# Order of the two projections in four mixtures of experts

### Which function is being tuned?

```python
# mixture 0: 16 experts + 1 shared, hidden 128      mixture 1: 8 + 1, hidden 128
act = silu(x @ Wu[e] + bu) * (x @ Wg[e] + bg) * w_full[:, e];  y += act @ Wd[e]; y += w_full @ bd
# mixture 2: 16 experts, hidden 384 for each of the two halves
h = x @ mlp1_w[e].T + mlp1_b
a = min(glu, 7) * sigmoid(1.702 * min(glu, 7)) * (clip(lin, -7, 7) + 1)
y += comb[:, e] * (a @ mlp2_w[e].T + mlp2_b[e])
# mixture 3: 8 experts, hidden 768
mid = relu(x @ W1[e].T + b1[e]);  out += w[:, e] * (mid @ W2[e].T + b2[e])
```

### What was edited?

The narrow first projections of a unit come first, except in a mixture's first unit. A second projection stands ahead of a wide first projection, in mixture 0 for its units 3 and 4, in mixture 2 for units 3 to 13 and unit 2 as before, in mixture 3 for units 2 to 7. In mixture 2 the second projections of unit 12 are put off until after the first ones of unit 15, so that those of units 12 to 15 end the mixture; the last unit's activation by blocks of 68 columns is gone. The product with the experts' biases (L663) takes all 128 rows of `cwT`, zeroed once, where it took one for each expert.

```diff
+FIRST_BETWEEN, LAST_BETWEEN = (3, 3, LAG, LAG), (4, 2, 13, 7)
...
-        def by_blocks(L, u):
-
-            return MOE[L]["kind"] == "swiglu" and u == MOE[L]["units"] - 1
+        def put_off(L, u):
+
+            return L == 2 and u == MOE[L]["units"] - 2
...
-                    for i in range(n_up):
+                    wide, narrow = list(range(len(wu))), list(range(len(wu), n_up))
+                    order = narrow + wide if u else wide + narrow
+                    for at, i in enumerate(order):
                         j = i - len(wu)
+                        if j < 0:
+                            for k in range(i * n_down // len(wu), (i + 1) * n_down // len(wu)):
+                                down_step(v, k)
...
-                            pe.matmul(hid[:, i * T:(i + 1) * T], wu[i], xm[:, :], start=(i == 0), stop=False)
+                            last = pe.matmul(hid[:, i * T:(i + 1) * T], wu[i], xm[:, :], start=(at == 0),
+                                             stop=(at == n_up - 1))
...
-                        for k in range(i * n_down // n_up, (i + 1) * n_down // n_up):
-                            down_step(v, k)
...
-                    between = m["kind"] != "silu" and LAG <= u < units - 1
+                    between = FIRST_BETWEEN[L] <= u <= LAST_BETWEEN[L]
...
-                        pe.matmul(ps[0:T, G_BANK, 256:256 + D], cwT[0:m["n"], :], V[f"b2_{L}"][0:m["n"], :], start=True,
+                        pe.matmul(ps[0:T, G_BANK, 256:256 + D], cwT[:, :], V[f"b2_{L}"], start=True,
                                   stop=True).then_inc(b2_psum, 1)
                     if u >= LAG and not between:
-                        down(u - LAG)
+                        for v in (() if put_off(L, u) else (u - LAG - 1, u - LAG) if put_off(L, u - 1) else (u - LAG,)):
+                            down(v)
...
+            pool.memset(cwT[:, :], 0.0).then_inc(zeros_set, 1)
...
                         ts(gate[:, f, 0:w], gate[:, f, 0:w], 7.0, None, ALU.min).then_inc(gate_min, 1)
+                        if put_off(L, u - 1):
+                            weighed(u - LAG - 1)
...
-                    if u >= LAG and m["kind"] != "silu":
+                    if u >= LAG and m["kind"] != "silu" and not put_off(L, u):
                         weighed(u - LAG)
```

More of the change, by code:

```diff
@@ L274, in build_tower @@
         act_ready = sem("act_ready")
-        act_block = sem("act_block")
         y_psum, y_added = sem("y_psum"), sem("y_added")
@@ L599, in down_step @@
                     e, b = UNITS_OF[U]["es"][k // m["down"]], k % m["down"]
-                    if by_blocks(L, u) and k < m["down"] - 1:
-                        pe.wait_ge(act_block, k + 1)
-                    elif by_blocks(L, u) or k == 0:
+                    if k == 0:
                         pe.wait_ge(act_ready, U + 1)
@@ L639, in up @@
                         if j < 0:
-                            pe.matmul(hid[:, i * T:(i + 1) * T], wu[i], xm[:, :], start=(i == 0), stop=False)
-                        else:
-                            last = pe.matmul(pairs[:, :, j, :], wl[j], xlow[:, :, :], start=False, stop=(j == x["h"] - 1))
-                        if i == n_up - 1:
+                            last = pe.matmul(hid[:, i * T:(i + 1) * T], wu[i], xm[:, :], start=(at == 0),
+                                             stop=(at == n_up - 1))
+                        else:
+                            last = pe.matmul(pairs[:, :, j, :], wl[j], xlow[:, :, :], start=(at == 0),
+                                             stop=(at == n_up - 1))
+                        if at == n_up - 1:
                             last.then_inc(h_psum, 1)
-                        for k in range(i * n_down // n_up, (i + 1) * n_down // n_up):
-                            down_step(v, k)
                 transpose_x(n)
@@ L662, in mixture @@
                         pe.wait_ge(cwT_ready, biased + 1)
-                        pe.matmul(ps[0:T, G_BANK, 256:256 + D], cwT[0:m["n"], :], V[f"b2_{L}"][0:m["n"], :], start=True,
+                        pe.matmul(ps[0:T, G_BANK, 256:256 + D], cwT[:, :], V[f"b2_{L}"], start=True,
                                   stop=True).then_inc(b2_psum, 1)
                     if u >= LAG and not between:
-                        down(u - LAG)
+                        for v in (() if put_off(L, u) else (u - LAG - 1, u - LAG) if put_off(L, u - 1) else (u - LAG,)):
+                            down(v)
             tokens()
             pe.wait_ge(ones_set, 3)
-            pe.wait_ge(zeros_set, 4)
+            pe.wait_ge(zeros_set, 5)
             attention(0, 0)
@@ L810, in functions @@
                         act_(th[:, f, 0:w], hidden_psum(U, 0), ACT.Tanh, scale=0.5).then_inc(th_ready, 1)
[L811 to L821, removed]
                     elif m["kind"] == "swiglu":
@@ L856, in _ @@
             sc_.wait_ge(ones_set, 3)
-            sc_.wait_ge(zeros_set, 4)
+            sc_.wait_ge(zeros_set, 5)
             attention(0, 0)
@@ L1190, in activations @@
                     last.then_inc(act_ready, 1)
[L1192 to L1215, removed]
                 def weighed(u):
@@ L1245, in mixture @@
                         weighed(u - LAG)
-                    if u < m["units"] and by_blocks(L, u):
-                        activations_by_blocks(u)
-                    elif u < m["units"] and m["kind"] != "relu":
+                    if u < m["units"] and m["kind"] != "relu":
                         activations(u)
-                    if u >= LAG and m["kind"] != "silu":
+                    if u >= LAG and m["kind"] != "silu" and not put_off(L, u):
                         weighed(u - LAG)
@@ L1261, in _ @@
             link(dve.memset(largest[:, :, :], NEVER))
-            dve.wait_ge(zeros_set, 4)
+            dve.wait_ge(zeros_set, 5)
             dve.wait_ge(tok_psum, 1)
```

### What did one profiled run look like?

The page is one execution under the profiler, slowest core; times in us unless marked ns, Lnnn a source line. Parts: engine busy times, 40 slices in busy tenths (PEclk is TensorE's granted clock), DMA queues, the critical chain, the costliest instruction groups (busy, mean ns, idle before and its releaser), DMA issues.

```text
span 178.6 us, 3724 instructions; the slowest of 8 cores (177.9 to 178.6 us)
## 1 busy us (share of the span) xinstructions
PE 171.3 (96%) x1382; PEld 151.3 (85%) x1382; DVE 93.7 (52%) x365; ACT 66.8 (37%) x274; POOL 3.0 (2%) x11
## 2 busy tenths in 40 slices
PE   7899999999999999999999999999899999999993
PEld 4579899897679789789899999999588799899982
DVE  2067747569467866767446465556877620110011
ACT  3024228461221023128454747686212234434330
POOL 4000001000000000000000000000000000000000
PEclk9999999999999999999999999999999999999999
DMA  5999999999999999500289996999700000000000
GB/s 150 218 314 322 340 308 361 315 330 324 359 324 337 334 335 348 200 2 0 68 291 283 313 345 239 341 287 313 264 0 6 0 0 4 0 0 0 6 0 12
DMA packets 6138, 35.69 MB, mean 200 GB/s; under 512 B 676, under 2 KB 1128, under 8 KB 5096
## 3 DMA queue, kind: packets, MB, share of 16 engines
q1 hardware_dynamic: 6120, 35.45, 61.0%
HBM read 35.39 MB, written 0.05 MB: 198 GB/s over the span
## 4 chain that ended last, share of the span: by engine, by line
PE 84%; DVE 6%; DMA 4%; ACT 2%; issue 2%; SPq 0%; DVEq 0%; ACTq 0%
PE ps L640 22%; PE ps L607 20%; PE ps L643 13%; PE ps L374 10%; DMA p_tok<-p_tok_dram 4%; PE ps L369 3%; PE ps L565 2%; PE ps L438 2%; PE ps L461 2%; PE ps L481 2%; PE ps L412 1%; DVE h L1233 1%; DVE st L916 1%; PE ps L531 1%; PE ps L497 1%
## 5 line engine op out<-in xcount | busy, mean ns | idle before, releaser
L607 PE MATMUL ps<-ring,actT 128*68 128x192 f32 x244 | 53.0, 328 | 0.7 <-DVE actT L1188 0.3
L640 PEld LDWEIGHTS ps<-xm,ring 128*128 128x128 f32 x392 | 50.9, 191 | 1.8 <-issue 0.6
L640 PE MATMUL ps<-xm,ring 128*128 128x68 f32 x392 | 50.9, 268 | 0.0
L374 PE MATMUL ps<-filler 128*128 128x256 bf16 x233 | 31.4, 282 | 2.1 <-POOL filler L870 1.1
L607 PEld LDWEIGHTS ps<-ring,actT 128*68 128x68 f32 x244 | 29.1, 141 | 4.6 <-DVE actT L1188 1.1
L643 PE MATMUL ps<-xlow,ring 128*128 128x136 f32 x196 | 29.8, 284 | 0.0
L374 PEld LDWEIGHTS ps<-filler 128*128 128x128 bf16 x233 | 22.8, 102 | 7.1 <-DVE mv L917 2.4
L643 PEld LDWEIGHTS ps<-xlow,ring 128*128 128x128 f32 x196 | 26.5, 190 | 0.5
L794 ACT ACTIVATE gate<-ps,bias_of 128x68 f32<-128x68 f32 x62 | 15.2, 315 | 20.9 <-PE ps L643 20.8
L1233 DVE SCALAR_TENSOR_TENSOR h<-ps,cw,h 68x192 f32<-68x192 f32 x22 | 9.0, 409 | 25.8 <-PE ps L607 25.8
L833 ACT ACTIVATE actT<-ps,bias_of 128x68 f32<-128x68 f32 x48 | 10.9, 324 | 13.7 <-PE ps L643 13.7
(11 more groups left out here) (202 smaller groups left out, 165.2 us busy)
## 6 DMA issues: line engine op xcount, KB each, us to landing
ring<-W_dram SPq DMA_DIRECT2D x24, 864.0 KB, 24.7
ring<-W_dram SPq DMA_DIRECT2D x8, 1152.0 KB, 8.6
p_l<-p_l_dram SPq DMA_DIRECT2D x1, 955.0 KB, 10.2
p_l<-p_l_dram SPq DMA_DIRECT2D x1, 905.0 KB, 28.1
shared<-patches_dram SPq DMA_DIRECT2D x2, 390.0 KB, 4.6
p_l<-p_l_dram SPq DMA_DIRECT2D x1, 595.0 KB, 8.2
ring<-W_dram SPq DMA_DIRECT2D x1, 576.0 KB, 19.9
p_m<-p_m_dram SPq DMA_DIRECT2D x1, 368.0 KB, 8.9
```

The costliest lines, as they stand in the source:

```text
L374: pe.matmul(ps[:, bank, 0:256], filler[:, 0:128], filler[:, :], start=True, stop=True)
L607: last = pe.matmul(y_of(L, e), actT[:, U % ACT_BUFS, k * T:(k + 1) * T], wd[k], start=(b == 0), stop=(b == m["down"] - 1))
L640: pe.matmul(hid[:, i * T:(i + 1) * T], wu[i], xm[:, :], start=(i == 0), stop=False)
```

### What were the times without the change?

| | us |
|---|---|
| time before, median of 3 (180.23 to 180.77) | 180.35 |
| profiled execution, its own time | 180.41 |
| its span, slowest core (cores: 177.9 to 178.6) | 178.6 |
| TensorE busy, 96% of the span | 171.3 |
| VectorE busy, 52% | 93.7 |
| ScalarE busy, 37% | 66.8 |
| span from 9.34 to 78.46, layers 0 and 1 with the attention of layer 2 | 69.1 |
| first product of mixture 2 to first of mixture 3, 78.46 to 146.03 | 67.6 |

### What did the forecast say?

The prediction took TensorE to bound every mixture, its pieces following without waits. Savings from cheaper neighbours, the 128-row bias product and the third mixture's end summed to 3.2 us, giving 177.1 us, between 176.2 and 178.6.

### What happened to the run time?

New time over old: 0.985, so faster.

The changed kernel takes 177.51 us (median of 4 runs, 177.30 to 178.55), the kernel before 180.32 us (180.23 to 180.77). The ratio is 0.985, with a 95% interval of 0.981 to 0.989. The profiled execution took 177.3 us, its span on the slowest core, core 0 as before, is 175.5 us instead of 178.6; the cores' median span went from 178.3 to 174.95 us.

The account below looks back on a forecast made before the run.

Parts of the forecast that it names:

- the sum: All savings forecast for the first, third and fourth mixtures, added together: 3.2 us.
- bias term: Bias product with 128 rows, in three mixtures: about 0.3 us saved in each, perhaps not all, so 0.7 us.
- The terms as written: 0.25 and 0.27 fourth mixture, 0.6 third, 0.3 first, 0.3 units without second projections between, 0.7 bias product, 0.7 third mixture's end.
- narrow-first order: Units without second projections between lose one change from wide to narrow: 0.06 us each, some 0.3 in all.
- The unit prices: Each second projection behind a wide instruction hides about 0.05 us; narrow ones lose 0.06 us behind wide ones.
- The step that failed: All mixtures: TensorE bounds them without waits; for the first, 0.3 us gained from three second projections in each of two units.
- The discount: Bias product: about 0.3 us in each of three mixtures, perhaps not all, so counted as 0.7 us.
- The end of the third mixture: With unit 12 put off, second projections near 2.9 us cover the last activation, one add follows: 0.7 us gained.
- The rival: First mixture's earlier second projections and third's whole-width last activation wait for ScalarE and VectorE, ending at 181.5; slower: 0.03.

### Why was the prediction right, and where it was not?

The forecast was 177.1 us with a range of 176.2 to 178.6; the time is 177.51 us, 2.8 less than before, and the profiled span fell by 3.1, where the sum said 3.2. (The terms as written, 0.25, 0.27, 0.6, 0.3, 0.3, 0.7 and 0.7, make 3.1.) The sum fits better than its terms: one failed, and a larger bias term and a wait that was not in the sum made up for it. That the total came out so close is in part luck.

**The main cause of the outcome** is the order of the projections in the mixtures with one expert in a unit. A wide first projection has a weight load of 128 columns and only 68 columns to move. In a row two of its instructions take 0.215 us (1.29 for twelve), and their loads follow each other without a gap (1.42 us for twelve); behind a second projection, which moves 192 columns, two take 0.17 us. That it is the load that sets the price in a row is my reading of the traces; no run varied the width of a load. With the second projections moved from the wide to the narrow ones, and nothing else altered, the kernel took 179.61 us, and the mixtures with 16 and 8 large experts got 1.19 and 1.05 us longer. The order alone, without the other parts of the change, made the cores' median span 2.0 us shorter than before (178.3 to 176.3), of 3.2 in all. About 1.1 of it is second projections moved behind wide ones, by the prices below (twelve units at 0.05, five at 0.05, one at 0.25); the rest is left for the narrow-first order, with 0.2 for the wait described below.

**The unit prices were right.** The forecast read them from the chain before: 0.05 us for each second projection behind a wide one, 0.06 lost for narrow ones behind wide ones. A unit of the third mixture went from 2.91 to 2.86 us, one of the fourth from 3.79 to 3.74, and its last unit, which had nothing between, from 3.99 to 3.74.

**The step that failed: "TensorE bounds every mixture here: its pieces of the chain follow each other without waits."** In the first mixture it doesn't hold. The sum had 0.3 us there for second projections behind wide ones, 0.3 at most for the bias product and a little for the new order; measured is a loss of 0.05 us (18.46 to 18.51). The mixture ends when the activations of its last two units are done, and one of them starts when unit 4's first projections are over. Second projections put among these first projections make each product cheaper and that result later: it came 13.42 us after the mixture's start, against 13.18 in the kernel before and 12.73 in the changed kernel with the second projections behind. From there ScalarE and VectorE need 2.65 us. With only that part undone the mixture took 17.97 us, 0.54 less than in the changed kernel, and TensorE's waits for activations there fell from 1.0 to 0.3 us. So this part of the change is a loss. The sign was there: TensorE's wait of 0.3 us on the mixture's last activation stood in the chain before.

**What the sum left out** is the same error with the other sign. At the start of the third mixture TensorE was held up in the kernel before: its first second projection, three wide pairs into unit 2, started with the end of unit 0's activation and took 0.54 us instead of 0.33, and the chain ran through ScalarE and VectorE. With the narrow products in front, 0.75 us of work comes before that second projection instead of after it. With wide ones first everywhere, the third mixture took 0.86 us longer than in the changed kernel, and TensorE stood still there for 0.5 us, while its steady units kept 2.86 us. In the kernel before the wait had three wide pairs ahead of it instead of one, so less was to be gained: from the mixture's start to the end of unit 2's first and second projections 7.62 us before, 7.26 after, where the prices account for about 0.1 of the 0.36.

**The bias product was mis-sized.** The forecast gave it 0.7 us (0.3 in each of three mixtures, less a discount) for taking all 128 rows instead of 17, 16 and 8, and named the change in the number of rows as the reason. With the fewer rows alone put back, each of three mixtures took 0.34 us longer, 1.02 in all: 0.14 in the product (0.33 to 0.47) and 0.20 in what stands behind it. The reason holds for so few rows: with 8 of them 0.28 us pass in which no weights are loaded, with 128 the next load runs under the product. It does not hold for any change, as no gap stands behind a product on 96 rows or a transpose on 68. The discount was not warranted. The small number of rows breaks the overlap, not the length of a load: 0.19 us with 8 rows, 0.20 with 128. The Trainium skill, "TensorE: Matmul & The Clock Gate", section "LDWEIGHTS (loading the stationary operand)", says of the load's length that it goes by columns and not by rows; by that rule the trace agrees.

**The end of the third mixture was right**, mechanism and size: 0.7 us forecast for putting off one unit's second projections, 0.78 us between the two traces (9.21 to 8.43 from unit 14's first product to the last add), and 0.80 with the putting off alone undone. The last activation is covered by three units' second projections instead of two, and one add instead of three follows the last product. In the fourth mixture the last relu still fitted under one unit's second projections, as forecast: 24 instructions there run in 3.92 us without a wait, and the relu is ready at 170.16 us, 0.6 before its result is read.

**The rival**, waits in the first mixture and for the whole-width last activation of the third that cost more than all gains, had the first place right and the size wrong: the waits there cost about 0.5 us, and over 4 were needed to end at 181.5. The last activation of the third mixture was ready 0.4 us before it was needed; only with the putting off undone did TensorE wait for it, 0.6 us.

**The narrow-first order** did what the sum said of it, 0.05 to 0.06 us for each narrow block that no longer stands behind a wide one. With wide ones first everywhere the first mixture took 0.16 us longer, which is three such blocks, and the fourth 0.29, which is two of them and 0.18 in its first second projection (0.51 instead of 0.33 us).

What stays open is why a product on 8 rows breaks the overlap, and why the first product behind a wait takes about 0.2 us longer.

### What carries over to other kernels?

Read the price of a matmul together with its neighbours: put a product with many moving columns ahead of each one with few columns and a wide load, and give a product on few rows (8 to 17 here) all 128, with zeros. Before summing such savings, look in each stage for the last point at which the chain passes through another engine: work placed before that point must come as late as it can, and work that nobody waits for may fill the time in front of it. In the first mixture here a dense order was wrong for the last but one full unit, whose result starts the tail.

### What did the runs show of the hardware?

- One product on 8 to 17 rows among products on 128 costs 0.34 us over the same product on 128 rows, though its weight loads are no longer: 0.14 in itself and 0.20 in the next. A product on 96 rows and a transpose on 68 leave no gap in the loads.
- A stretch behind a wait costs more than the wait: the first second projection took 0.54 instead of 0.33 us, and the six instructions behind the wait at the end of a mixture 1.21 instead of 0.98, about 0.2 us each time.
- The time of a run is that of its slowest core, and in some executions one or two cores end 1.3 to 2.1 us behind the median, some at a granted clock of 0.99, most at 1.0: in one of the kernel before the slowest span is 180.4 us (clock 1.0) where the median is 178.4. With the bias product on fewer rows this happened in three executions of four, all with one span of 177.6 to 177.8 where the median is 176.1, so its time of 179.44 us overstates the loss; the spans' median, up 1.0 us, and the stages agree with each other.
